# GpSimd's additions of probability blocks wait for VectorE's standardized rows in steps 3 and 5

## What was changed

In step 3, if batch `h` is there, GpSimd also waits for the standardized rows of stream `a0` before its first addition, and in step 5, if batch `f` is there, for the third standardized rows of stream `f0`. Nothing else is changed; no work is added or removed.

```diff
-            def sum_blocks(g, p, s, h):
+            def sum_blocks(g, p, f, s, h):
 
                 causal(g, 2, 0)
                 if g + 1 < ALL_PAIRS:
                     pool.wait_ge(negmax_ready, g + 2)
                 if p in (1, 3, 5) and s is not None:
                     pool.wait_ge(parts_ready, s * GROUPS0 + p // 2 + 2)
                 if p == 7 and h is not None:
                     pool.wait_ge(parts_ready, h * GROUPS0 + 1)
+                if p == 3 and h is not None:
+                    pool.wait_ge(rows_ready["a0"], h + 1)
+                if p == 5 and f is not None:
+                    pool.wait_ge(rows_ready["f0"], f * 3 + 3)
                 if g:
                     work_wait(pool, "sum", g - 1)
                 pool.wait_ge(prob_masked, 4 * (g + 1))
...
-                    sum_blocks(o.g, p, o.s, h)
+                    sum_blocks(o.g, p, f, o.s, h)
```

## The computation

```python
x = x + _L0_attn_ref(_layernorm(x), Wq, Wk, Wv, g_scale)   # stream "a0": 16 heads of 8
x = x + _L0_ffn_ref(_layernorm(x), ...)                    # stream "f0": one of 8 experts
x = x + _L1_attn_ref(_layernorm(x), w_q, w_k, w_v, w_o)    # 16 heads of 64, causal
x = x + _L1_ffn_ref(_layernorm(x), ...)                    # two of 8 experts

# _L1_attn_ref
a = jnp.where(causal_forbidden, -jnp.inf, q @ k.T / 8)
y = softmax(a) @ v
```

## Baseline

| | us |
|---|---|
| median of 3 runs (1552.97 to 1562.78) | 1553.49 |
| the profiled execution's own time | 1558.71 |
| its span | 1557.0 |
| PE busy in the span | 1333.0 (86%) |
| DVE busy | 960.1 (62%) |
| ACT busy | 863.6 (55%) |
| POOL busy | 604.2 (39%) |
| of the chain that ended last: PE, DVE, ACT | 64%, 21%, 8% |
| mean granted TensorE clock, full speed as 1 | 0.94 |

### Its profile

One profiled execution on the slowest core, in us unless ns is written; L12 is line 12 of the kernel. 1 busy time (PEld: TensorE's weight loads), 2 busy tenths in 40 slices (PEclk: granted clock), 3 DMA queues, 4 the chain that ended last, 5 costly groups with the idle time before them and its releaser, 6 DMA issues.

```text
span 1557.0 us, 28423 instructions
## 1 busy us (share of the span) xinstructions
PE 1333.0 (86%) x9302; PEld 805.6 (52%) x9302; DVE 960.1 (62%) x3308; ACT 863.6 (55%) x1679; POOL 604.2 (39%) x783
## 2 busy tenths in 40 slices
PE   3777898998899889998999899979888886988982
PEld 1233445554455445544554455545555554877872
DVE  3566655666666666766666656564665563675784
ACT  3765665656565656565566565745443453554563
POOL 1000332233243424332533254325344455556675
PEclk8879999999999999999999999989999998999997
DMA  8060990000000000000000000000102001142322
GB/s 316 1 240 1 9 4 1 1 8 8 1 13 10 8 1 15 8 8 1 15 8 8 1 15 1 8 1 24 45 8 78 4 8 35 39 112 59 111 82 87
DMA packets 65454, 54.67 MB, mean 35 GB/s; under 512 B 41016, under 2 KB 51648, under 8 KB 65056
## 3 DMA queue, kind: packets, MB, share of 16 engines
q1 hardware_dynamic: 60768, 43.48, 14.3%
q0 software_dynamic: 4544, 9.38, 1.8%
HBM read 21.03 MB, written 31.81 MB: 34 GB/s over the span
## 4 chain that ended last, share of the span: by engine, by line
PE 64%; DVE 21%; ACT 8%; issue 3%; another core or an unknown queue 1%; POOL 1%; DMA 0%; SPq 0%; ACTq 0%; POOLq 0%; DVEq 0%
PE outs L1757 9%; PE scores L1739 9%; PE work L1679 9%; DVE scores L1233 6%; PE outs L1883 6%; PE work L1786 4%; PE outs L1962 4%; PE scores L1708 3%; ACT a_buf L943 3%; DVE a_buf L1202 3%; PE work L1769 3%; PE scores L1870 3%; DVE ra L1226 2%; ACT ra L949 2%; PE scores L1950 2%
## 5 line engine op out<-in xcount | busy, mean ns | idle before, releaser
L1233 DVE CUSTOM_DVE_ANT_0 scores<-scores,mask_qk 128x512 f32<-128x512 f32 (+3 forms) x512 | 239.0, 518 | 207.0 <-PE scores L1708 203.1
L937 ACT ACTIVATE big<-scores 128x1024 f32<-128x1024 f32 (+1 forms) x192 | 169.4, 882 | 264.4 <-PE scores L1739 262.1
L786 POOL TENSOR_SCALAR_AFFINE_SELECT big<-big 128x256 f32<-128x256 f32 x256 | 101.6, 409 | 550.0 <-ACT big L937 549.8
L943 ACT ACTIVATE a_buf<-scores 128x1024 f32<-128x1024 f32 x256 | 248.9, 1029 | 51.9 <-PE scores L1870 51.6
L1739 PE MATMUL scores<-ra 64*128 64x512 f32 (+3 forms) x1536 | 186.6, 348 | 30.1 <-ACT big L937 17.5
L802 POOL TENSOR_TENSOR big<-big 128x768 f32<-128x768 f32 x64 | 116.7, 1823 | 125.5 <-DVE parts L1268 86.1
L1757 PE MATMUL outs<-big 128*64 128x512 f32 (+3 forms) x1024 | 163.8, 465 | 0.0
L1739 PEld LDWEIGHTS scores<-ra 64*128 64x128 f32 x1536 | 122.8, 190 | 77.9 <-ACT big L937 34.7
L1226 DVE TENSOR_TENSOR ra<-work,ra 128x512 fp32r<-128x512 f32 x128 | 88.3, 690 | 120.9 <-ACT ra L949 120.8
L1883 PE MATMUL outs<-a_buf 128*16 128x512 f32 x1024 | 145.1, 642 | 1.5 <-ACT a_buf L943 1.4
L1018 ACT ACTIVATE big<-scores,b_sb 128x128 f32<-128x128 f32 x312 | 89.4, 369 | 77.9 <-PE scores L1950 37.6
(11 more groups left out here) (223 smaller groups left out, 2600.2 us busy)
## 6 DMA issues: line engine op xcount, KB each, us to landing
sorted_rows<-xrows SPq DMA_DIRECT2D x34, 520.0 KB, 6.8
qkT<-sorted_rows SPq DMA_DIRECT2D x78, 65.0 KB
a_buf<-in_w SPq DMA_DIRECT2D x2, 2048.0 KB, 8.0
a_buf<-in_x SPq DMA_DIRECT2D x8, 256.0 KB, 2.7
x_rows<-x SPq DMA_DIRECT2D x8, 256.0 KB, 2.0
ra<-x_rows SPq DMA_DIRECT2D x8, 256.0 KB
a_buf<-choice_rows SPq DMA_DIRECT2D x6, 256.0 KB, 3.9
yT<-choice_rows SPq DMA_DIRECT2D x5, 256.0 KB
```

The lines of the kernel that those rows point to most:

```text
L937: activation(prob1(g, i), d[:, :, 0:256] if i == 2 else d, ACT.Exp, scale=SCALE1).then_inc(unit_free("pair", g, i), 1)
L943: activation(prob0(c)[:, i * 1024:(i + 1) * 1024], unit_wait(act, "cosine", c, i), ACT.Exp).then_inc(unit_free("cosine", c, i), 1)
L1233: return v.tensor_tensor_reduce(scores_, scores_, mask_qk[:, SEQ - width:SEQ], -1.0, 3e38, ALU.add, ALU.min, neg_max[:, qt, j:j + 1])
```

## On the chip

Change in run time: -2.6%.

| | before | after |
|---|---|---|
| median, us | 1553.23 | 1513.62 |
| range, us | 1551.82 to 1562.78 | 1512.98 to 1516.25 |
| ratio (95% interval) | | 0.9737 (0.9702 to 0.9771) |
| profiled execution's own time, us | 1558.71 | 1512.98 |
| its span, us | 1557.0 | 1511.3 |

The change takes off 39.6 us, 2.6%. The profiled execution of the kernel before was itself about 5 us above its median, so the two spans lie 45.7 us apart. The surplus sits near its end: from the last standardizing operations (1348.7 us) to the end its trace takes 208.3 us, and the six other traces of this case take 201.3 to 202.0; it holds a wait of TensorE of 4.6 us, near 1412 us, that the trace of the kernel after lacks.

The account below looks back on a forecast made before the run. TensorE carries most of the chain but idles for VectorE's stretched operations. Step 5's 22 us and step 3's 7 us give 29 us, to 1524; 8 us of clock gives 1516 us, 8 times in 10 between 1502 and 1531.

Parts of the forecast that it names:

- The collision and its place: GpSimd's additions stretch VectorE's four standardizing operations by 3.16 us in step 5 and 1.90 in step 3, both on the chain.
- 7 x 3.16 = 22 us: Step 5, whose condition holds in 7 passes: each regains the 3.16 us by which the additions stretch VectorE's operations.
- Step 3 was put at 7 us: Step 3, in 5 passes, one hardly stretched: about 4 x 1.75 us of TensorE idling regained.
- a third of 23 us, 8 us: Behind both pauses, full clock would save 2.3 and 1.7 us, over 11 places up to 23 us; a third counted.
- the pause of 1.0 us: Step 5 still leaves TensorE pausing 4.17 - 3.16 = 1.0 us, a reason to count only part of the clock loss.
- The delay is free: Later additions cost little; rival: they stretch following operations as much and later causal masks hold TensorE, 1557 us; slower: 0.01.

## Review

### Why the prediction was right

The main cause of the measured 39.6 us: before the change GpSimd's operations on SBUF held VectorE's four standardizing operations back, on the path that TensorE waited on. In step 5 it was the additions of probability blocks; in step 3 it was the last of them and, for the most part, the addition and copy of second rows that GpSimd ran right behind. The four operations took 4.26 us in step 5 and take 1.11 now; in step 3 they took 3.00 and take 1.10. Both directions were shown on the chip. With the additions of those steps left out, and no new wait, the kernel took 1516.9 us, as good as the change (1513.6) within the intervals. With the waits in place and VectorE held for 4.56 us by repeats of its own in step 5, it took 1539.8 us.

- **The collision and its place.** The prediction said that the additions stretch the operations by 3.16 and 1.90 us, and that both stretches lie on the chain. Measured: 3.15 us in six passes of step 5, and 1.90 to 2.2 us in four of step 3. Size and place were right. For step 3 the prediction named the wrong holder in part: of its 1.9 us only 0.5 fell beside an addition of probability blocks and 1.4 beside the second rows' addition and copy. The wait cured both, since the second rows stand behind the additions in GpSimd's program and moved with them. The prediction noted that they move, but not that they were holding VectorE.
- **"7 x 3.16 = 22 us" for step 5.** Mis-sized a little. The prediction held step 5 to lose 3.16 us in each of seven passes. In the last pass the operations took only 1.88 us before, so the seven places held 6 x 3.15 + 0.77 = 19.7 us. Step 3 was put at 7 us, with one of its five passes hardly stretched, and held 8.4; that pass (0.5 us) is the one without second rows. Together they held 28.1 us, where the prediction summed 29.
- **The clock, counted as a third of 23 us, 8 us.** TensorE ran at a lower granted clock behind each pause, and the prediction expected a third of that loss back. The medians leave 39.6 - 28.1 = 11.5 us beyond the operations. The size was near, but one share for both places was wrong. Behind step 3 the fall went altogether: 16 products took 3.98 us before and 2.38 after, 1.6 us in each of four passes. Behind step 5 a fall stayed, as the prediction had warned for the pause of 1.0 us that is left there: over the 8 us behind the pause the mean clock was 0.69 before and 0.79 after in four of the six passes. Beyond the operations a pass gained about 0.9 us, 5.5 in six.
- **The value of each wait.** The prediction's sum gave step 5 three times the share of step 3. Alone, the wait of step 3 gave 1532.6 us and that of step 5 gave 1532.4, about 21.5 us each. The stretches that each cures shrank by 15 and 26 us. With the wait of step 3 alone the stretches behind step 5 shrank by 4.3 us as well, since less was lost to the clock behind the uncured pause. Other falls of the clock, of 1.2 to 1.6 us each, stand between step 2 and step 3 in some passes of a trace and not in others, and the executions of one kernel differ by as much as several of them (1527 to 1535 us with the wait of step 5 alone, at mean clocks of 0.950 to 0.941). How much of the clock's share belongs to which wait isn't settled more closely than some 5 us.
- **The delay is free.** The prediction said so, since the sum is first used a step later and the operations that the additions now meet read PSUM. Those kept their times beside an addition: 0.68 us each for the normalization and the low part of k. With the additions gone the kernel was no faster (1516.9 us) than with them delayed (1513.6).

### What to carry to other kernels

Where an operation of VectorE from SBUF to SBUF takes several times its shortest duration, look at what GpSimd runs beside it. If TensorE waits behind that operation, and GpSimd's result is needed much later, let GpSimd wait: a semaphore wait that adds idle time to GpSimd bought 2.6% here. Price such a wait by the longest and the shortest duration of the same form, at each place on the chain, and then look at the clock behind the pause that it removes. List everything that GpSimd runs beside the held operation, by its times: work queued behind the one you suspect may be the larger part, as in step 3 here. One such hold is left in this kernel: a group of standardizing operations in step 1 takes 1.92 to 2.11 us in six passes, before and after the change. Whether a wait there would pay was not tried.

### What the runs showed of the hardware

- The additions of GpSimd (1.82, 1.28 and 0.74 us) last as long beside the standardizing operations as away from them, but for one of 0.74 that took 0.85; those operations went from 0.34 to as much as 1.86 us. Operations of VectorE with one input in PSUM were not held: 0.68 us beside an addition and without one. The Trainium skill, page "SBUF — State Buffer", section "Who interferes with whom", says that an operation with at most one input in SBUF, outside the two-port modes, does not contend with GpSimd. The trace agrees.
- TensorE's granted clock fell behind a pause of only 1.0 us: in the kernel after it had a mean of 0.79 over the 8 us behind that pause in five passes of step 5. In the sixth the pause was 1.43 us and the clock stayed at 1.00, so the length of the pause alone doesn't decide it. With the former 4.2 us pause of step 5 mostly filled by repeated transposes, and 1.48 us of it left, the clock fell too, to 0.73 over 5 us. Behind step 3, where TensorE's wait of 1.75 us went, it stayed at 1.00 where it had been 0.66.
- Extra TensorE work in a pause made the kernel 0.6% faster (ratio 0.9938, 0.992 to 0.9956). Over the 8 us behind it the mean clock was 0.79 in five passes, where it had been 0.61 in one and 0.69 in four.
